# Retention weights behind the last tile of x, and tile 0's attention behind its second cycle's layers

**Profile.** How to read it: one execution, slowest core, us unless ns; L and a number is a source line. 1 busy time by engine, 2 the same in 40 slices (tenths; PEclk the granted TensorE clock), 3 DMA queues, 4 the chain that set the end, 5 groups by cost and what they waited for, 6 DMA issues and landing times.

```text
span 786.2 us, 16818 instructions; the slowest of 8 cores (777.5 to 786.2 us)
## 1 busy us (share of the span) xinstructions
PE 682.7 (87%) x6048; PEld 574.6 (73%) x6048; DVE 654.9 (83%) x941; ACT 545.7 (69%) x1084; POOL 44.5 (6%) x83
## 2 busy tenths in 40 slices
PE   0365587999999999999999999999999999999770
PEld 0243354888888888888888888888888888888640
DVE  1697662968989898989898989898989898998767
ACT  0135223678787878787878788887979796969561
POOL 5000000000101010101010101010101000010000
PEclk9997896999999999999999999999999999999985
DMA  8999943003131313131313130313122221320211
GB/s 145 316 274 238 318 138 114 1 2 121 56 121 55 122 54 122 55 122 54 122 55 121 43 116 40 114 43 118 59 108 68 83 93 60 117 108 3 107 54 54
DMA packets 13680, 80.84 MB, mean 103 GB/s; under 512 B 2080, under 2 KB 2080, under 8 KB 4640
## 3 DMA queue, kind: packets, MB, share of 16 engines
q1 hardware_dynamic: 12880, 75.06, 27.1%
q0 software_dynamic: 720, 4.72, 4.1%
HBM read 67.68 MB, written 16.81 MB: 107 GB/s over the span
## 4 chain that ended last, share of the span: by engine, by line
PE 80%; DMA 8%; DVE 5%; ACT 4%; issue 3%; SPq 0%; DVEq 0%; ACTq 0%
PE pb L898 22%; PE pb L928 14%; PE pb L874 14%; PE pb L886 13%; PE pb L931 9%; DMA xr<-x_n 6%; PE pb L908 6%; DVE bnst L577 2%; PE pb L916 2%; DMA Gb<-x_n 2%; ACT h L444 1%; ACT h L431 1%; PE pb L853 1%; ACT h L438 0%; ACT L401 0%
## 5 line engine op out<-in xcount | busy, mean ns | idle before, releaser
L898 PE MATMUL pb<-h,w2b 128*128 128x256 bf16 x1536 | 181.4, 279 | 8.6 <-ACT h L431 8.6
L898 PEld LDWEIGHTS pb<-h,w2b 128*128 128x128 bf16 x1536 | 152.6, 100 | 33.1 <-issue 12.8
L431 ACT ACTIVATE h<-pre,svec_s 128x256 bf16<-128x256 f32 x256 | 115.7, 522 | 42.5 <-DVE pre L682 41.1
L928 PE MATMUL pb<-svb,wtsb 128*128 128x256 bf16 x1024 | 134.9, 276 | 1.9 <-issue 1.1
L874 PE MATMUL pb<-xnb,w1b 128*128 128x256 bf16 x1024 | 125.4, 275 | 0.0
L928 PEld LDWEIGHTS pb<-svb,wtsb 128*128 128x128 bf16 x1024 | 99.8, 99 | 18.1 <-issue 5.8
L874 PEld LDWEIGHTS pb<-xnb,w1b 128*128 128x128 bf16 x1024 | 100.0, 98 | 15.9 <-issue 1.2
L438 ACT ACTIVATE h<-pb,svec_s 128x256 bf16<-128x256 f32 x192 | 78.6, 472 | 34.4 <-PE pb L898 32.4
L931 PE MATMUL pb<-xnb,diag 128*128 128x256 bf16 x640 | 91.7, 274 | 0.0
L886 PE MATMUL pb<-xnb,w1b 128*128 128x256 bf16 x512 | 87.3, 272 | 0.0
L634 DVE TENSOR_TENSOR_SCAN scanb<-a_s,carry,xn 128x256 f32<-128x256 f32 x128 | 83.8, 723 | 0.1
(11 more groups left out here) (116 smaller groups left out, 923.7 us busy)
## 6 DMA issues: line engine op xcount, KB each, us to landing
xn<-x_t SPq DMA_DIRECT2D x16, 1024.0 KB, 4.9
xr<-x_t SPq DMA_DIRECT2D x16, 1024.0 KB, 8.4
y_t<-xr SPq DMA_DIRECT2D x15, 1024.0 KB, 3.8
xr<-x_n SPq DMA_DIRECT2D x7, 1024.0 KB, 21.5
sret<-w_ret_t SPq DMA_DIRECT2D x4, 1024.0 KB, 33.7
MR<-scr_stats SPq DMA_DIRECT2D x14, 256.0 KB, 6.3
Zb<-x_n SPq DMA_DIRECT2D x3, 1024.0 KB, 18.1
Gb<-x_n SPq DMA_DIRECT2D x3, 1024.0 KB, 12.8
```

The source lines that it names most:

```text
L431: act.activation(out=h1[0][:, 2 * j + m, :], in_=pre[:, n % 4, m, :], func=AF.Gelu, bias=svec[:, SV_B1 + 2 * j + m:SV_B1 + 2 * j + m + 1]) ...
L898: i = pe.matmul(out=bank[:, m * TT:(m + 1) * TT], lhsT=w2b[:, cc, e * P:(e + 1) * P], rhs=h1[c == 0][:, cc, :], start=(cc == 0), stop=(cc ...
L928: pe.matmul(out=o, lhsT=wtsb[:, c, e * P:(e + 1) * P], rhs=svb[:, c, :], start=(c == 0), stop=False)
```

**Starting point.**

| what | before |
|---|---|
| median of 3 runs | 787.66 us (786.47 to 851.74) |
| profiled execution, time | 787.82 us |
| its span on the slowest core (core 3) | 786.2 us |
| PE (TensorE) busy | 682.7 us, 87% |
| DVE (VectorE) busy | 654.9 us, 83% |
| ACT (ScalarE) busy | 545.7 us, 69% |
| HBM read, written | 67.68 MB, 16.81 MB |

**Reference program.**

```python
xn = layernorm(x)
# recurrent part
s  = scan(a * s + (1 - a) * xn)            # along the rows, a = sigmoid(decay_logit)
y  = s @ W.T + b + conv5(xn)               # conv5: 5 taps along the rows, per feature
# three coupling cycles
gf  = global_net(mean of xn over all rows) # 1024 -> 512 -> 256 -> 1
out = xn
for _ in range(3):
    tf  = coupling_net(out)                # 1024 -> 1024 -> 512 -> 256 -> 1
    c   = 0.1 + adaptive_range * (0.7 * gf + 0.3 * tf - 0.5) * 2
    out = out + c * twist(out)             # twist: swaps quarters of the features, with signs
return x + y * silu(out)
```

**Modification.**

- The queue of x: tiles 0 and 1 of the ring, then x of tile 0, then all other ring tiles, then x of tile 1 and the four retention weight tiles, each in a buffer of its own (two of them ring buffers whose last tile has been added up).
- The load of w1 starts when ring tile 1 has landed, w2 and w3 one group of statistics later, gw1 and gw2 when ring tile 14 has landed.
- VectorE: normalisation of tile 1 behind the global sums; scaling of the retention weights behind cycle 1 of tile 0, in the loop.
- TensorE: no attention ahead of the loop; tile 0's attention as a whole behind layer 4 of its second cycle. The sums and layers ahead of the loop are in a new order.
- ScalarE: the square roots, casts and evictions follow that order.

```diff
@@ sync
-                if i >= 2:
-                    sync.wait_ge(s_wc, i - 1)
-                sync.dma_start(out=sv_[i % 2][:], in_=wts_h[i]).then_inc(s_wst[i % 2], 16)
+                sync.dma_start(out=w_stage[i][:], in_=wts_h[i]).then_inc(s_wst[i], 16)
...
             ring_load(0)
+            ring_load(1)
             x_load(0)
-            ring_load(1)
-            ring_load(2)
+            for i in range(2, NT):
+                ring_load(i)
             x_load(1)
-            ring_load(3)
-            ring_load(4)
             w_load(0)
             w_load(1)
-            for i in range(5, 10):
-                ring_load(i)
+            sync.wait_ge(s_z, 13)
             w_load(2)
-            ring_load(10)
-            ring_load(11)
+            sync.wait_ge(s_z, 14)
             w_load(3)
-            for i in range(12, NT):
-                ring_load(i)
@@ gpsimd
-            pool.dma_start(out=w1b[:], in_=w1_h).then_inc(s_w1, 16)
...
+            pool.wait_ge(s_rl[1], 16)
+            pool.dma_start(out=w1b[:], in_=w1_h).then_inc(s_w1, 16)
...
-            pool.wait_ge(s_r, 2)
+            pool.wait_ge(s_r, 3)
             pool.dma_start(out=w2b[:], in_=w2_h).then_inc(s_w2, 16)
             pool.dma_start(out=w3b[:], in_=w3_h).then_inc(s_w3, 16)
-            halo(0)
-            pool.wait_ge(s_r, 4)
+            pool.wait_ge(s_rl[14 % 5], 16 * (14 // 5 + 1))
             pool.dma_start(out=gw1b, in_=g1_h).then_inc(s_g1, 16)
             pool.dma_start(out=gw2b[:], in_=g2_h).then_inc(s_g2, 16)
-            for k in range(1, NT):
+            for k in range(NT):
                 halo(k)
@@ scalar
             root(2)
+            root(3)
             for j in range(4):
                 gelu_u(0, j)
                 keep_uv(0, j)
                 if j == 1:
-                    root(3)
-            root(4)
-            cast_x(1)
+                    root(4)
+            root(5)
             cast_scan(0)
+            root(6)
             gelu2(0, 0, 0)
             gelu2(0, 0, 1)
             gelu3(0, 0)
             tanh_k(0, 0)
-            for g in range(5, 8):
+            for g in range(7, 10):
                 root(g)
-            evict(0, 0)
-            evict(0, 1)
-            root(8)
-            evict(0, 2)
-            root(9)
...
-            evict(0, 3)
...
                 if k >= 1 and k + 1 < NT:
                     evict(k, 2)
+                if k + 1 < NT:
                     cast_x(k + 1)
...
+                if k == 0:
+                    for j in range(4):
+                        evict(k, j)
+                        gelu_pre(k, 2, j)
                 for j in range(4):
                     if k + 1 < NT:
                         gelu_u(k + 1, j)
-                    gelu_pre(k, 2, j)
+                    if k >= 1:
+                        gelu_pre(k, 2, j)
@@ vector
             normalise(0)
+            stats(2)
+            inverse(2)
+            scan(0)
             dve.wait_ge(s_w1, 16)
             dve.tensor_scalar(out=w1n[:], in0=w1b[:, 2:6, :], scalar1=-1.0, scalar2=None,
                               op0=ALU.mult).then_inc(s_w1n, 1)
-            stats(2)
-            inverse(2)
-            normalise(1)
-            scan(0)
-            stats(3)
-            inverse(3)
-            scale_w(0)
-            scale_w(1)
...
-            for g in range(7, 10):
+            for g in range(3, 10):
                 stats(g)
                 inverse(g)
-            turn(1)
+                if g == 5:
+                    turn(0)
...
                               op0=ALU.subtract, op1=ALU.mult).then_inc(s_gd, 1)
+            normalise(1)
+            turn(1)
             dve.wait_ge(s_ga, 3)
...
                 cycle1(k)
+                if k == 0:
+                    for i in range(4):
+                        scale_w(i)
@@ tensor
             z_sum(2)
+            z_sum(3)
             pe.wait_ge(s_w1, 16)
             pe.wait_ge(s_w1n, 1)
             pe.wait_ge(s_cast, 1)
-            u_net(0, 0)
-            v_net(0, 0)
-            u_net(0, 1)
-            v_net(0, 1)
-            z_sum(3)
-            u_net(0, 2)
-            v_net(0, 2)
-            u_net(0, 3)
-            v_net(0, 3)
-            for i in range(4, 7):
+            for j in range(2):
+                u_net(0, j)
+                v_net(0, j)
+            z_sum(4)
+            z_sum(5)
+            for j in range(2, 4):
+                u_net(0, j)
+                v_net(0, j)
+            for i in range(6, 12):
                 z_sum(i)
             pe.wait_ge(s_w2, 16)
             layer2(0, 0)
             pe.wait_ge(s_w3, 16)
             layer3(0, 0)
             layer4(0, 0)
-            for i in range(7, 12):
+            for i in range(12, NT):
                 z_sum(i)
-            pe.wait_ge(s_wc, 4)
-            pe.wait_ge(s_diag, 1)
-            for e in range(4):
-                attention(0, e)
-            z_sum(12)
-            z_sum(13)
-            attention(0, 4)
-            attention(0, 5)
-            z_sum(14)
-            z_sum(15)
...
-            attention(0, 6)
-            attention(0, 7)
-
             for k in range(NT):
...
                 layer4(k, 1)
-                if k >= 1:
-                    for e in range(cut[3], NCH):
-                        attention(k, e)
+                if k == 0:
+                    pe.wait_ge(s_wc, 4)
+                    pe.wait_ge(s_diag, 1)
+                for e in range(0 if k == 0 else cut[3], NCH):
+                    attention(k, e)
```

More of the change, by code:

```diff
@@ L74, in build_nc @@
     place(("mr", 0), 4)
-    place(("mr", 1), 5)
+    place(("mr", 1), 7)
     for j in range(4):
@@ L82, in build_nc @@
     place(("l4", 0, 0), 5)
-    for d in range(4):
-        place(("a", 0, d), d)
     place("gz", 4)
@@ L87, in build_nc @@
     place("g2", 6)
-    place("g3", 7)
+    place("g3", 4)
     for k in range(NT):
@@ L98, in build_nc @@
         place(("l4", k, 1), 7)
+        if k == 0:
+            place(("a", k, 0), 0)
+            place(("a", k, 1), 1)
+            place(("a", k, 2), 5)
+            place(("a", k, 3), 6)
         if k + 1 < NT:
@@ L179, in build_nc @@
         ring = [xr[0], xr[1], Zb, Gb, xn[2]]
+        w_stage = [sv_[0], sv_[1], Zb, Gb]
         z_sb = scanb[:, 0, :]
@@ L198, in build_nc @@
         s_g2 = sem("s_g2")
-        s_wst = [sem(f"s_wst{i}") for i in range(2)]
+        s_wst = [sem(f"s_wst{i}") for i in range(4)]
         s_rl = [sem(f"s_rl{i}") for i in range(5)]
@@ L615, in normalise @@
                 if k < 2:
-                    dve.wait_ge(s_full[4 + k], slot[("mr", k)][1] + 1)
-                    mr4 = pb[4 + k][:].rearrange("p (b s q) -> p b s q", b=2, s=2)
+                    dve.wait_ge(s_full[slot[("mr", k)][0]], slot[("mr", k)][1] + 1)
+                    mr4 = pb[slot[("mr", k)][0]][:].rearrange("p (b s q) -> p b s q", b=2, s=2)
                 else:
@@ L628, in scan @@
             def scan(k):
-                dve.wait_ge(s_xn, max(k + 1, 2))
+                dve.wait_ge(s_xn, k + 1)
+                if k == 0:
+                    dve.wait_ge(s_full[slot[("mr", 1)][0]], slot[("mr", 1)][1] + 1)
                 if k >= 1:
@@ L641, in scale_w @@
             def scale_w(i):
-                dve.wait_ge(s_wst[i % 2], 16 * (i // 2 + 1))
+                dve.wait_ge(s_wst[i], 16)
                 for b in range(2):
                     c = 2 * i + b
-                    w = dve.tensor_scalar(out=wtsb[:, c, :], in0=bl(sv_[i % 2])[:, b, :],
+                    w = dve.tensor_scalar(out=wtsb[:, c, :], in0=bl(w_stage[i])[:, b, :],
                                           scalar1=oma[:, c:c + 1], scalar2=None, op0=ALU.mult)
```

**Predicted.** The prediction took transfers, not TensorE, to bound the kernel until about 104 us. It summed -19 (c0col) + 11.4 (attention) - 2.5 (ScalarE's wait) + 1.5 (normalising, low clock) to about -9 us: 778 us, range 767 to 789 us.

**Effect.** The edit hardly moved the run time (-0.23%).

The changed kernel takes 785.85 us (median of 20 runs), the kernel before 787.09 us in the same runs: a ratio of 0.9977 with a 95% interval of 0.9968 to 0.9986. It is faster, by 0.23% or some 1.8 us by this ratio, for which runs in the chip's slower state are left out (the two medians differ by 1.2 us), against 9 us forecast; the 778 us of the forecast was 8 us too low, inside its range of 767 to 789 us. The profiled execution spans 783.6 us on its slowest core (core 2; before 786.2 us on core 3).

The account below looks back on a forecast made before the run.

Parts of the forecast that it names:

- That the kernel was bound by transfers up to 104 us: Until about 104 us the kernel is bound by its transfers, not by TensorE; the hardware queue needs 3.03 us per MB.
- `c0col` at 101 us, 19 us earlier: Ahead of tile 0's cycles: the global net's scaled constants stand at about 101 us instead of 120.50, counted as -19 us.
- what was forecast of it: In the stream ahead of the last x tile: retention weights and x taken out, 5.2 MB x 3.03 = 16 us.
- The attention's price, 11.4 us at the full clock,: Tile 0's attention leaves TensorE's waiting time for a stretch TensorE limits: 8 x (0.87 + 0.55) = 11.4 us more.
- The 1 to 2 us for a low clock and for normalising tile 1: A low clock at the start and normalising tile 1 behind the global sums cost some 1 to 2 us, counted +1.5.
- The 2.5 us for ScalarE's wait for the last attention bank: ScalarE's 4.96 us wait for the last attention bank goes, worth about 2.5 us less.
- That the weight scaling fits into VectorE's idle time: Scaling the retention weights fits into VectorE's 12.42 us of idle time, so no time was added for it.
- The strongest way to the other side: Statistics, square roots and sums hold the stream; c0col gains only 4 us, attention runs at low clock, kernel near 796 us.

**Why the prediction was wrong.**

**The main cause of the measured outcome.** The change trades a shorter stream for work that had been free. Tile 0's attention ran among the last loads of x, where TensorE waited for x anyway; the change puts its 11.4 us (12.8 on the two slowest cores) at some 120 us, at the head of a stretch in which TensorE has hardly any idle time. Moved alone, in the kernel before, it left `c0col` where it was (118.06 us against 118.31) and made the kernel 13 us slower, 799.48 us against 786.52. The shorter stream brings `c0col` 12.7 us forward (105.56 against 118.31). The two nearly cancel, and 785.85 us against 787.09 remains.

**That the kernel was bound by transfers up to 104 us** was right: the last tile of x landed at 105.3 us, its statistics began 2.0 us later, and taking the attention out of that stretch let the sums end only 0.3 us earlier.

**`c0col` at 101 us, 19 us earlier: the step that failed.** `c0col`, the scaled constants of the global net, stand at 105.6 us, 12.7 us earlier, and the 6 us that are missing are most of the 7 us between the forecast and the measured gain. The stream gave what was forecast of it: the last tile of x landed 18.8 us earlier. The forecast took this gain for that of `c0col`, as if the chain of statistics, square roots and sums behind the last tile stayed as long as it was. From landing to `c0col` it was 13.0 us and became 19.1 (medians of the cores). The forecast named the square roots, the late weights and the normalisation of tile 1; it gave the first two no price of their own.

- Of these 6.1 us, 4.0 lie ahead of the last tile's statistics, which begin 6.0 us behind its landing instead of 2.0. VectorE waits 6.5 us (before, for the same tiles, 0.4) for the square root of tiles 12 and 13, which stands behind tile 0's first cycle on ScalarE. With that square root moved ahead the sums stood 3.6 us earlier, but `c0col` only 1.1, since the global net's weights then came last.
- 1.4 us lie between those statistics and the sums, in TensorE's products there, the last sums and the small product behind them: 1.7 + 1.0 us instead of 1.1 + 0.6. The granted clock there was 0.68 on the slowest core and 0.50 on another (96 to 104 us), and 1.00 before the change (110 to 114 us), where the attention stood among these products.
- 0.7 us lie behind the sums: on five cores VectorE still normalises tile 1 when the global net is done, on three the net's weights, asked for behind tile 14, land too late (105 us on the slowest). With the weights asked for three tiles sooner the wait for them was gone, but the last tile landed 7.9 us later and `c0col` stood 1.6 us later.
- The order of GpSimd cost the stream a gain beyond the forecast. The wait for ring tile 1 was put ahead of w1, and with it ahead of the 40 selects that build the convolution's diagonals. They now run from 14.3 to 24.1 us, and a copy of 4 elements on VectorE stands 8.64 us beside them. With the selects built first the copy takes 0.17 us, the last tile lands 3.5 us earlier, `c0col` comes 2.4 us earlier and the kernel takes 781.79 us (2 us less than the changed kernel by the two ratios to the kernel before). The Trainium skill ("SBUF — State Buffer", section "Who interferes with whom") says that a copy in one of VectorE's two-port modes and GpSimd share a port pair as an exclusive lock, and that the second to issue blocks until the first finishes. The trace agrees that the copy is blocked; but one select takes 0.25 us, and the copy was held through some 35 of them, which the page doesn't state. In which mode the copy ran, the trace doesn't show.

Taken away one at a time, the stall beside the selects gave `c0col` 2.4 us and the square root 1.1. What all of them together would bring was not measured, so the rest of the 6 us is located by these waits without having been taken away.

**The attention's price, 11.4 us at the full clock,** was right: 11.4 us on six cores. On the two slowest it was 12.8; there the first output took 1.86 + 1.07 us instead of 0.87 + 0.55, and the granted clock of the slowest core was 0.53 between 110 and 120 us and 0.83 between 120 and 130. **The 1 to 2 us for a low clock and for normalising tile 1** fit these 1.4 us, and up to 0.7 us at `c0col`.

**The 2.5 us for ScalarE's wait for the last attention bank** were mis-sized. The wait went from ahead of cycle 2 (ScalarE now waits for the attention behind that cycle's layers, 4.15 us on the slowest core), and ScalarE's first activation of cycle 2 came 3.0 us behind `c0col` instead of 5.3; but the last layer of that cycle came only 0.8 us sooner behind it, 14.9 instead of 15.7 us (medians; on the slowest cores 15.3 instead of 17.0).

**That the weight scaling fits into VectorE's idle time** was right: 5.51 of 12.42 us are left behind it.

**The strongest way to the other side,** a stream held by statistics, square roots and sums, with `c0col` only 4 us earlier, came about in part: that chain took most of the 6.1 us, where this way had 15.

Behind `c0col` the forecast had 11.4 - 2.5 + 1.5 = +10.4 us, and +10.9 us were measured. With 12.7 us instead of 19 in front of it, -8.6 us becomes some -1.8.

**What to carry to other kernels.**

Work that fills the waits of a stretch bound by transfers costs nothing there; before it is moved to make that stretch shorter, its length on the engine that limits the new place is set against the gain, and here the two were 11.4 to 12.8 and 12.7 us. A gain in transfers is followed through the chain behind them: here the last tile landed 18.8 us earlier and its consumer stood 12.7 us earlier. A wait put into an in-order queue holds everything behind it, also work that has nothing to do with it: look through the whole queue for what now runs later, and beside what. Where several chains end together, relieving one shows little, and a forecast that counts any alone is too good.

**What the runs showed of the hardware.**

A copy of 128 x 4 float32 elements on VectorE, usually 0.17 us, took 8.5 to 9.5 us on the eight cores of the changed kernel while GpSimd ran 40 selects back to back, and ended some 0.4 us ahead of the last of them. It need not be the copy: on one core of the kernel with the attention cut away the copy came just ahead of the selects and took 0.19 us, and the four scalings of 128 x 128 elements behind it took 10.17 us instead of 0.87. The statistics over 512 elements were not touched in the same company: 2.47 us for four of them, with the selects running beside them in the experiment that built the diagonals first. Nor were all small instructions held: in the kernel before and in that experiment VectorE's set-up instructions of 0.17 to 0.22 us took 0.32 to 0.39 us beside the selects. What decides between a doubled time and a wait for the whole row of selects was not found out.

A matrix product left out can make the next ones dearer: with tile 0's attention cut to 8 of its 104 products, tile 1's first layer started 9.9 us sooner, but TensorE waited 2.90 us for a bank, its granted clock was 0.83 instead of 1.00 between 130 and 140 us, and the kernel gained only some 7 us.

Work that fills a wait can also keep up the clock of what stands beside it: with tile 0's attention among the last sums of x TensorE was busy for 9.62 us of the 10 us from 100 us on, at a granted clock of 0.97, and did the last sums and the small product behind them in 1.1 + 0.6 us; with the attention moved away alone it was busy for 4.91 us there, at 0.54, and the same products took 1.6 + 1.0 us (medians of the cores; the windows are those of the slowest).
